# Stage 1 of a metaformer layer on a plan of depths: each step of a row at its own distance behind the load

### Which function is being tuned?

```python
fg = sigmoid(x_ri @ Wf + bf + 2.0); ig = sigmoid(x_ri @ Wi + bi)
delta = softplus(x_ri @ Wd + bd) * 0.1
# Ar, Ai, Br, Bi: spectra of the taps (per row, width and channel), A scaled to 0.95*sigmoid(|A|)
Bx_r = Br * x_r - Bi_ * x_i;  Bx_i = Br * x_i + Bi_ * x_r
inp_r = delta[..., :c] * ig[..., :c] * Bx_r;  inp_i = delta[..., c:] * ig[..., c:] * Bx_i
def step(h, _):                                   # 16 times, from zero
    h_r, h_i = h
    Ah_r = Ar * h_r - Ai * h_i;  Ah_i = Ar * h_i + Ai * h_r
    return ((fg_r * Ah_r + inp_r, fg_i * Ah_i + inp_i), None)
x = x + L0_conv(_ln_c(x))
# then, with t = tokens of x:
Wx = BatchNorm(_ln_t(t) @ W.T);  yt = sigmoid(Wx_t + y(t-1) @ V.T)   # sequential over the tokens
x = t + ys
```

### Which lines change?

Stage 1 is written anew for all five engines. The body of the loop (now four rows long, with eight rows written out ahead of it and three more iterations behind) gives each step its own distance: a step with `on(r - d)` works in iteration r on row r - d, with d from 0 to 3, and within an iteration the steps stand in a new order. There are four x buffers in place of three and two input vectors in place of one; the trace and determinant buffers stay single. Four sums that VectorE made become transfers issued by GpSimd that add at their target, beside the one of the forget gates that was there (two halves into each x buffer for the matrix and scalar parts are also as before). Constants of some products change so that plain sums suffice. The two products of 2048 columns are made in halves of 1024. TensorE's units are in another order; each waits for the last reader of its bank.

```diff
-            X = [sb(f"x_row{i}", [P, NB, C]) for i in range(3)]
+            X = [sb(f"x_row{i}", [P, NB, C]) for i in range(4)]
-            VV = sb("inp_vec", [P, NB, C])
+            VVS = [sb(f"inp_vec{i}", [P, NB, C]) for i in range(2)]
...
+            LAST_DEPTH = 3
+                for r in range(2 * 4):
+                    row(r, r % 4)
+                with eng.Fori(2, ROWS // 4) as i:
+                    for m in range(4):
+                        row(4 * i + m, m)
+                for r in range(ROWS // 4 * 4, ROWS + LAST_DEPTH):
+                    row(r, r % 4)
...
# VectorE
-                        at("softplus", lambda h: TT(full(SP, h), full(SP, h), full(RL, h), A))
-                        at("trace2", lambda h: STT(TR2[:, :, :], DT1[:, :, :], -2.0, TR2[:, :, :], M, A), square="det2")
-                        at("e1", lambda h: STT(HS1[:, :, :], HS1[:, :, :], -0.25, DT1[:, :, :], A, S), square="trace1_half_sq")
-                    at("n2", lambda h: TT(KK[:, :, :], KK[:, :, :], NN[:, :, :], A), needs="dk2")
-                        at("b_straight", lambda h: TT(full(PA, h), full(XN, h), cf2(4, True, NB), M))
+                        TT(full(PAS[(m - 1) % 2], 0), full(XN, 0), cf2(coef[(m - 1) % 2], 4, True), M)
...
+                        TT(full(PAS[(m - 1) % 2], 1), full(XN, 1), cf2(coef[(m - 1) % 2], 4, True), M)
...
+                    if on(r - 2):
+                        v.wait_ge(gate_read_1, 11 * (r - 2) + 11)
+                        v.wait_ge(soft_added, 16 * (r - 1))
+                        STT(full(IG, 0), full(SP, 0), 0.1, full(IG, 0), M, M).then_inc(gain, 1)
...
+                    if on(r - 3):
+                        v.wait_ge(level1_2, 3 * (r - 3) + 3)
+                        v.wait_ge(n2_added, 16 * (r - 2))
+                        STT(HS2[:, :, :], HS2[:, :, :], 1.0, KK[:, :, :], A, S).then_inc(b1_ready, 1)
# GpSimd, whole body
+                    if on(r - 1):
+                        pool.wait_ge(soft_log, r)
                         pool.sem_inc(pool_step, 1)
+                        nc.gpsimd.dma_start(SP[:, :, :], RL[:, :, :], accum_op=ALU.add).then_inc(soft_added, 16)
+                    if on(r - 2):
+                        pool.wait_ge(level2, 6 * (r - 2) + 4)
+                        pool.sem_inc(pool_step, 1)
+                        nc.gpsimd.dma_start(KK[:, :, :], NN[:, :, :], accum_op=ALU.add).then_inc(n2_added, 16)
+                        pool.wait_ge(matrix_part, 2 * (r - 2) + 1)
+                        pool.sem_inc(pool_step, 1)
+                        nc.gpsimd.dma_start(halves(X[(m - 2) % 4], 0), halves(PAS[(m - 2) % 2], 0), accum_op=ALU.add).then_inc(matrix_added0, 16)
+                    if on(r - 1):
+                        pool.wait_ge(coef_step_1, 7 * (r - 1) + 7)
+                        pool.wait_ge(forget_summed, 16 * r)
+                        TT(TR1[:, :, :], FSUM[:, :, :], coef[(m - 1) % 2][:, 0, :].unsqueeze(1).broadcast_to([P, NB, H]), ALU.mult).then_inc(trace1_ready, 1)
+                        pool.wait_ge(forget_prod_ready, r)
+                        TT(DT1[:, :, :], FPROD[:, :, :], coef[(m - 1) % 2][:, 3, :].unsqueeze(1).broadcast_to([P, NB, H]), ALU.mult).then_inc(det1_ready, 1)
...
+                        pool.wait_ge(trace1_sq, r)
+                        pool.sem_inc(pool_step, 1)
+                        nc.gpsimd.dma_start(TR2[:, :, :], DT1[:, :, :], accum_op=ALU.add).then_inc(trace2_added, 16)
+                    if on(r - 2):
+                        pool.wait_ge(matrix_part, 2 * (r - 2) + 2)
...
+                        nc.gpsimd.dma_start(halves(X[(m - 2) % 4], 1), halves(PAS[(m - 2) % 2], 1), accum_op=ALU.add).then_inc(matrix_added1, 16)
+                    if on(r - 1):
+                        pool.wait_ge(trace1_half_sq, r)
+                        pool.sem_inc(pool_step, 1)
+                        nc.gpsimd.dma_start(HS1[:, :, :], DT1[:, :, :], accum_op=ALU.add).then_inc(e1_added, 16)
+                    if on(r - 2):
...
+                        pool.wait_ge(scalar_part, r - 1)
+                        pool.sem_inc(pool_step, 1)
+                        nc.gpsimd.dma_start(halves(X[(m - 2) % 4], 0), halves(VVS[(m - 2) % 2], 0), accum_op=ALU.add).then_inc(x1_ready0, 16)
...
+                        nc.gpsimd.dma_start(halves(X[(m - 2) % 4], 1), halves(VVS[(m - 2) % 2], 1), accum_op=ALU.add).then_inc(x1_ready1, 16)
+                    if on(r):
+                        pool.wait_ge(gate_read_1, 11 * r + 8)
+                        pool.sem_inc(pool_step, 1)
+                        nc.gpsimd.dma_start(FSUM[:, :, :], FGS[m % 2][:, 1, :, :], accum_op=ALU.add).then_inc(forget_summed, 16)
+                        TT(FPROD[:, :, :], FGS[m % 2][:, 0, :, :], FGS[m % 2][:, 1, :, :], ALU.mult).then_inc(forget_prod_ready, 1)
+                    if on(r - 2):
+                        pool.wait_ge(var2_ready, r - 1)
+                        if from_row(r - 2, 1):
+                            pool.wait_ge(norm_stored, 32 * (r - 2))
                         TT(rstd2[:, :], moment[1][5][:, :], minus_half[:, :], ALU.pow).then_inc(root2_ready, 1)
```

More of the change, by code:

```diff
@@ L22 @@
 START_TOL = 2.0 ** -19
[L26 to L35, removed]
+ROOT_HALF = 0.5 ** 0.5
 def metaformer(nc, x, gate_w, gate_b, taps, dft, ident_in, ffn_w, ffn_v, gamma, beta, out):
@@ L51, in metaformer @@
     TILES = CHUNKS
[L52 to L60, removed]
+    assert NB * SB == P and C == P and ROWS % 4 == 0 and BLOCKS % 4 == 0 and BLOCKS >= 8 and TILES % 8 == 0
     x1_dram = nc.dram_tensor("x1_dram", [T, NB, C], F32, kind="Internal").ap()
@@ new lines, in metaformer @@
+            pool_step = sem("pool_step")
+            a_cross = sem("a_cross")
+            a_straight = sem("a_straight")
+            ah_sums = sem("ah_sums")
+            b1_ready = sem("b1_ready")
+            b_cross0 = sem("b_cross0")
+            b_cross1 = sem("b_cross1")
+            bx_sums_1 = sem("bx_sums_1")
+            bx_sums_2 = sem("bx_sums_2")
+            coef_raw = sem("coef_raw")
+            coef_step_0 = sem("coef_step_0")
+            coef_step_1 = sem("coef_step_1")
+            coef_sums = sem("coef_sums")
@@ new lines, in metaformer @@
+            det1_ready = sem("det1_ready")
+            det2_ready = sem("det2_ready")
+            e1_added = sem("e1_added")
+            fah3 = sem("fah3")
+            fah_ready_2 = sem("fah_ready_2")
+            forget_prod_ready = sem("forget_prod_ready")
+            forget_summed = sem("forget_summed")
+            gain = sem("gain")
+            gate_read7 = sem("gate_read7")
+            gate_read_1 = sem("gate_read_1")
+            gate_sums7 = sem("gate_sums7")
+            gate_sums_1 = sem("gate_sums_1")
@@ new lines, in metaformer @@
+            gram_added = sem("gram_added")
+            guess_ready = sem("guess_ready")
+            inp_ready = sem("inp_ready")
+            level1_2 = sem("level1_2")
+            level2 = sem("level2")
+            lnx_ready = sem("lnx_ready")
+            mag2_ready = sem("mag2_ready")
+            mag_guess_ready = sem("mag_guess_ready")
+            mag_sig_ready = sem("mag_sig_ready")
+            matrix_added0 = sem("matrix_added0")
+            matrix_added1 = sem("matrix_added1")
+            matrix_part = sem("matrix_part")
@@ new lines, in metaformer @@
+            n2_added = sem("n2_added")
+            n_sums = sem("n_sums")
+            newton_ready = sem("newton_ready")
+            norm1_ready = sem("norm1_ready")
+            norm2_ready = sem("norm2_ready")
+            norm_stored = sem("norm_stored")
+            root2_ready = sem("root2_ready")
+            scalar_coef = sem("scalar_coef")
+            scalar_part = sem("scalar_part")
+            soft_added = sem("soft_added")
+            soft_exp = sem("soft_exp")
+            soft_log = sem("soft_log")
@@ L146, in metaformer @@
[L146 to L169, removed]
@@ L313, in add_gram @@
                             last = nc.tensor.matmul(psM[:, 0:C + 1], LNX[:, b, 0:C], LNX[:, b, 0:C + 1], start=False,
-                                                    stop=last_one and b == NB - 1)
+                                                    stop=fixed((r - 3)) and (r - 3) == ROWS - 1 and b == HB - 1 and 1 == 0)
                         last.then_inc(gram_added, 1)
-                    def gates(first, end):
-                        if not has_next(r):
-                            return
-                        for u in range(first, end):
-                            g, k = divmod(u, 3)
-                            pe.wait_ge(xnt_ready, NGRP * (r + 1) + g + 1)
-                            if from_row(r, 0) or u >= 4:
-                                pe.wait_ge(gate_read, UNITS * (r + 1) + u - 3)
-                            for b in range(4):
-                                last = nc.tensor.matmul(psG[:, u % 4, b * C:(b + 1) * C], XNT[:, 4 * g + b, :], wg[:, k * C:(k + 1) * C],
```

(148 more changed lines are left out.)

828 lines of the change are left out of this document (395 added, 433 removed).

### What does the profiler show before the change?

One profiled execution on the slowest core, in us unless ns is written; L12 is line 12 of the kernel. 1 busy time (PEld: TensorE's weight loads), 2 busy tenths in 40 slices (PEclk: granted clock), 3 DMA queues, 4 the chain that ended last, 5 costly groups with the idle time before them and its releaser, 6 DMA issues. The chain is left out here.

```text
span 8088.6 us, 120723 instructions
## 1 busy us (share of the span) xinstructions
PE 6450.6 (80%) x32270; PEld 4674.5 (58%) x32270; DVE 7291.9 (90%) x14951; ACT 5910.5 (73%) x12020; POOL 1954.4 (24%) x1157
## 2 busy tenths in 40 slices
PE   6777777777777777777777777777777769999998
PEld 4555555555555555555555555555555547888887
DVE  8999999999999999999999999999999966666664
ACT  7777777777777777777777777777777755555554
POOL 2322223323333322322233222233233310000000
PEclk8888888888888888888888888888888889999999
DMA  3434444344444444444443443443444438888887
GB/s 84 94 94 94 94 94 95 93 92 96 96 96 96 96 96 96 96 96 96 94 93 93 94 94 93 95 95 93 93 96 96 96 80 187 193 203 205 193 206 156
DMA packets 993535, 898.22 MB, mean 111 GB/s; under 512 B 78416, under 2 KB 894544, under 8 KB 976464
## 3 DMA queue, kind: packets, MB, share of 16 engines
q1 hardware_dynamic: 900688, 554.81, 25.4%
q0 software_dynamic: 92160, 335.59, 21.8%
HBM read 284.13 MB, written 270.53 MB: 69 GB/s over the span
## 5 line engine op out<-in xcount | busy, mean ns | idle before, releaser
L272 PE MATMUL ps_add<-prod_a,ident 128*128 128x512 f32 x2048 | 1287.3, 716 | 1006.6 <-DVE prod_b L710 1002.8
L327 PE MATMUL ps_gate<-gate_w,xn_t 128*128 128x128 f32 x12288 | 1656.1, 297 | 368.0 <-ACT forget L457 368.0
L327 PEld LDWEIGHTS ps_gate<-gate_w,xn_t 128*128 128x128 f32 x12288 | 1615.7, 212 | 513.3 <-ACT forget L457 372.8
L272 PE MATMUL ps_add<-prod_b,ident 128*128 128x512 f32 x2048 | 1162.4, 652 | 0.0
L272 PEld LDWEIGHTS ps_add<-prod_a,ident 128*128 128x128 f32 x2048 | 386.6, 224 | 1158.3 <-DVE prod_b L710 964.4
L496 ACT ACTIVATE xn<-x_row,nmr_x,rstd_x 128x128 f32<-128x128 f32 x2048 | 826.9, 481 | 212.2 <-DVE prod_b L710 212.2
L1139 ACT ACTIVATE y_t<-ps_z,vec 128x256 f32<-128x256 f32 x1056 | 499.4, 473 | 457.9 <-PE ps_z L1073 457.9
L504 ACT ACTIVATE ln_x<-x_row,nmr_x,rstd_x 128x128 f32<-128x128 f32 x2048 | 802.4, 499 | 18.5 <-DVE nmr_x L665 18.5
L272 PEld LDWEIGHTS ps_add<-prod_b,ident 128*128 128x128 f32 x2048 | 447.3, 218 | 626.8 <-issue 626.8
L1216 DVE TENSOR_TENSOR out_half<-x_block,ps_out 128x512 f32<-128x512 f32 x512 | 349.9, 686 | 392.6 <-PE ps_out L1041 341.1
L1203 DVE TENSOR_SCALAR ln_block<-x_block,norm 128x128 f32<-128x128 f32 x2112 | 578.8, 344 | 121.3 <-DMA x_block<-x_dram 117.0
(11 more groups left out here) (151 smaller groups left out, 14421.0 us busy)
## 6 DMA issues: line engine op xcount, KB each, us to landing
x_block<-x_dram SPq DMA_DIRECT2D x264, 512.0 KB, 5.8
x_row<-in_x_dram SPq DMA_DIRECT2D x256, 512.0 KB, 5.4
x_row<-prod_a POOLq DMA_DIRECT2D x256, 512.0 KB, 6.1
x_row<-inp_vec POOLq DMA_DIRECT2D x256, 512.0 KB, 4.8
x_dram<-x_row SPq DMA_DIRECT2D x128, 1024.0 KB, 3.9
out_dram<-out_half SPq DMA_DIRECT2D x1024, 128.0 KB, 3.1
forget_sum<-forget POOLq DMA_DIRECT2D x128, 512.0 KB, 5.4
dft_row<-in_dft_dram SPq DMA_DIRECT2D x128, 64.0 KB, 5.2
```

The source lines that it names most:

```text
L272: last = nc.tensor.matmul(psA[bank][:, :, :], ident[:, :], four(t, g), start=t is terms[0], stop=t is terms[-1])
L327: last = nc.tensor.matmul(psG[:, u % 4, b * C:(b + 1) * C], XNT[:, 4 * g + b, :], wg[:, k * C:(k + 1) * C], start=True, stop=True)
```

### How fast was the old version?

| | before |
|---|---|
| median of 3 runs | 8108.79 us (8103.61 to 8112.28) |
| profiled execution: time, span | 8090.4 us, 8088.6 us |
| busy over the span: TensorE, VectorE, ScalarE, GpSimd | 80%, 90%, 73%, 24% |
| TensorE's granted clock, mean | 0.877 |

### What did the forecast say?

VectorE was taken to bound stage 1 at 44.3 us per row, 45.3 with waits; 128 rows give 5798, plus 1541 unchanged, 60 for filling and draining, 20 for median over profiled span: 7420 us, range 7300 to 7620.

### Faster or slower?

Slower: a run takes 0.75% more time than it did.

| | before | after |
|---|---|---|
| median of 3 runs | 8108.79 us | 8166.97 us (8164.84 to 8176.19) |
| profiled execution: span | 8088.6 us | 8165.1 us |
| one row of stage 1, start to start (1000 to 5000 us) | 51.20 us | 52.04 us |
| VectorE per row: busy, idle | 49.9 us, 1.3 us | 48.8 us, 3.2 us |

The change made the kernel slower: ratio 1.0075, 95% interval 1.0052 to 1.0098. The forecast was 7420 us, 7300 to 7620.

What follows compares the result with a forecast made beforehand.

Steps and rivals of the forecast that it cites:

- Five operations of 1024 columns leave VectorE, 5.7 us per row: Stage 1, VectorE: four sums, one in two halves, become transfers that add, removing 5.7 us per row.
- VectorE's bound is then 44.3 us per row: Stage 1, VectorE: 51.16 - 5.7 + 0.1 (split products) - 1.3 (idle time) = 44.3 us per row.
- One us per row for waits on transfers: Stage 1: 1 us per row allowed for waits on the added transfers, making the row 45.3 us.
- The accumulating transfers double and DMA gets busier, not binding: Stage 1 DMA: accumulating transfers grow from 2.5 MB to 5 MB per row, with DMA share near 78%.
- 60 us more for filling and draining: Start and end of stage 1: deeper filling and draining adds 60 us to the kernel.
- The way to the other side was the softplus buffer's loop, at 52 us a row: Single softplus buffer: its loop grows past 51.2 us with DMA crowding; 52 us a row, 8280 us; slower given 0.05.

### Why was the prediction wrong?

**The main cause.** The change put three 64-column products of VectorE, each with two inputs in SBUF, among the operations that run while GpSimd multiplies trace1 and det1. The first of them stands still until both of GpSimd's products are done: 4.89 us on average (77 rows) instead of 0.22, 4.7 us of the 5.7 us that the moved sums free. With only these three products moved behind VectorE's statistics, and every transfer as the change has it, the kernel took 7775.5 us against 8096.8 us for the kernel before (0.960), where the change alone stands at 1.0075. In the kernel before, one such product moved into GpSimd's time took 1.14 us instead of 0.32 and made the kernel 1.1% slower.

**The Trainium skill on this.** "SBUF — State Buffer", section "Who interferes with whom", says: "A DVE instruction with two SBUF inputs contends with a GpSimd instruction that reads SBUF". This case's traces agree: 5.01 us for the two-input product beside GpSimd's two products, but, with the small products moved, 0.69 us for a product with one input in PSUM and 0.86 us for four statistics beside the same GpSimd products, as they take elsewhere. They do not agree for every operation of GpSimd: beside its power of 128x16 (3.91 us), which reads SBUF too, VectorE's products with two inputs in SBUF took 1.22 and 1.24 us, as elsewhere.

**What the prediction said, step by step.**

- *Five operations of 1024 columns leave VectorE, 5.7 us per row.* Right: they are gone, and were 1.13 us each. With one of these sums (n2) put back on VectorE the kernel was slower by 1.3%.
- *VectorE's bound is then 44.3 us per row.* This step failed, and it is the main one. It took each operation's duration from the kernel before as its own, but a duration there holds only beside what GpSimd did then. The kernel before had GpSimd's two products wait for the gain (the product of softplus and input gate), so that they fell on statistics and PSUM products (starts at 3021.68 and 3024.00 us, statistics from 3021.43). The change lists the small product right behind the gain's first half, and GpSimd's products begin at the same moment. VectorE was busy 48.8 us per row after the change, not 44.3. With the three small products moved it was busy 44.7 us, so the count of the work was right and its placing was not.
- *One us per row for waits on transfers.* Too little, and this alone would have missed the range as well: VectorE was idle 3.2 us per row, and 4.4 us with the small products moved, where the kernel took 7775.5 us against the 7620 us at which the range ended. Of the 3.2, 2.1 us are waits before the operation that needs n2, of which 1.0 comes from one row in four, where nothing in the profile releases it. Another 0.7 us are the wait for a gate, in the same one row in four, and 0.25 us that for a square made by ScalarE.
- *Behind those rows is a term that the prediction lacked*: the turn of the loop, the jump back to the start of its body. In the row behind it TensorE's first product stands 6.8 us on average with nothing that releases it, VectorE's 4.3 us. The kernel before turned once in six rows, not in every row, and the changed kernel once in four. Behind a turn of the kernel before TensorE stood 2.3 us, ahead of a wait of 7.7 us for VectorE that it had in every row, and VectorE lost 0.3 us. With eight rows per turn instead of four the changed kernel took 0.7% less and the one with the small products moved 1.05% less.
- *The accumulating transfers double and DMA gets busier, not binding.* Right: the DMA share is 0.69, 0.5 MB land in 4.5 to 6.8 us, the 1 MB of softplus in 7.1 us. Only the transfer of n2, issued right behind that 1 MB, takes 10.1 us.
- *60 us more for filling and draining.* Wrong in sign, and small: what is left of the span beside 128 rows fell from 1535 to 1504 us.
- *The way to the other side was the softplus buffer's loop, at 52 us a row.* The row did come to 52.04 us, but not for this reason: the first half of the gain, which reads that buffer, has no wait in the trace after, and the second half waits for a gate and not for the transfer. The kernel got slower by another way.

The sum by what was measured: 51.20 - 5.7 + 0.1 for the split products + 4.7 for the stall + 1.9 for more idle time (3.2 against 1.3) = 52.2, measured 52.04 us per row.

**The loop's turn and the Trainium skill.** "Runtime: NRT & Kernel Launch", section "Instruction fetch mechanics", says that a taken branch to a target outside the prefetched window forces a fetch before execution can go on. The waits of 4.3 and 6.8 us behind each turn fit it. The profile's DMA queues of the kind "instruction" moved 8 packets in the 20 us around each of two such turns (3044 to 3064 and 3252 to 3272 us) and 0 to 3 in six other stretches of 20 us. That an engine waited for one of them is not shown.

**How far it is settled.** The stall as main cause is shown by moving the three products away from it, and again by the two rows in which GpSimd's product began 0.6 us behind the first small product and that took its 0.22 us. All the operations that stalled have two inputs in SBUF, and none of the statistics and PSUM products beside the same products of GpSimd did; the inputs were not varied alone. That the waits behind a turn come from the turn is shown by turning half as often; what an engine waits for there is open. The best kernel run here, with both causes reduced (small products behind the statistics, eight rows per turn), took 7693.4 us, 0.950 of the kernel before. The 270 us that still part it from the forecast lie in the turns left, 1.4 us per row of waiting for n2, 0.3 us in the small product, and 0.44 us per row in a product of 1024 columns that GpSimd's forget product at times stops (1020.24 us: 4.06 us long); how these would add up if all were removed was not tried.

### What carries over to other kernels?

When work is reordered on VectorE, first mark where GpSimd's elementwise products fall and put statistics and operations that read PSUM there; a product with two inputs in SBUF that is listed right behind their start stands still, and its size does not matter (64 columns took 5 us here). Look for the stall in durations that are out of line with their shape, since it counts as busy time and shows in no list of waits. A loop's turn cost VectorE 4.3 us and TensorE 6.8 us here, so let it fall where the engine waits anyhow, or turn less often.

### What did the runs show of the hardware that was not expected?

- A product of 128x64 took 5.01 us beside two GpSimd products in a row, and the stall reached over both; in the kernel before with a small product moved 1.3 us into the first of the two, it ended with the first (1.14 us). Why one waits for both products and the other for one only was not tried.
- Not every operation of GpSimd does this: its power of 128x16 ran 3.9 us (3030.74 to 3034.65 us in the kernel before), and VectorE's 1024-column products beside it took 1.21 to 1.24 us, as always.
- The stall goes both ways. GpSimd's forget product often starts while a product of VectorE with 1024 columns and two inputs in SBUF is running. Whether it started 0.3, 0.5 or 0.6 us behind that product, it ended 3.4 us after the product's start (3.12, 2.9 and 2.79 us long), and when it started about 1 us or more behind, it took 2.67 us. VectorE's product took 1.22 us in all of these.
- Which of the two waits does not follow from the starts in the record. With the small products moved and eight rows per turn, GpSimd began 0.3 us behind VectorE in 71 rows; in 58 of them GpSimd's product was the longer (3.12 us), in 13 VectorE's was (4.06 us).
